# A router of one graph layer: five-tile turns against one stream of tiles

## The edit

The router's turns of five become one stream: VectorE adds a tile, takes the moments of the tile before and aggregates the one before that, and the roots of a set (5, 5, 5, 5, 3 and 2 tiles) come at fixed places in that stream. Transposes have three PSUM banks, products five; TensorE transposes two tiles ahead. GpSimd adds the bias of 15 tiles (two operations each), VectorE of 10. The top two and the gap of their logits are computed at the router's end; its one-hots lie in buffers that are free then. The wait for the row table moves to the end of the dispatch plan's transfers.

```diff
--- before.py
+++ after.py
@@ -538,126 +538,196 @@
         has = ph.sb("has_edges", [P, NODE_TILES])
         aT = ph.sb("sums_T", [P, RING, 2, P])
         tmp = ph.sb("logit_parts", [P, NODE_TILES, E0])
+        top = ph.sb("top8", [P, NODE_TILES, 8])
+        idx = ph.sb("top8_idx", [P, NODE_TILES, 8], U32)
+        idxf = ph.sb("top8_idx_f", [P, NODE_TILES, 8])
+        S.hot1 = S.attn[:, 0:NODE_TILES * E0].rearrange("p (t e) -> p t e", e=E0)
+        S.hot2 = S.kvbd[:, :, :].rearrange("p c n -> p (c n)")[:, 0:NODE_TILES * E0].rearrange(
+            "p (t e) -> p t e", e=E0)
+        ph.for_gathers("table_out")
+        S.table_out = ph["table_out"]
         block = ph.block()
-        fives = [range(k * RING, (k + 1) * RING) for k in range(T5)]
-        ends = lambda k: slice(k * RING, (k + 1) * RING)
+        sizes = (5, 5, 5, 5, 3, 2)
+        first = [sum(sizes[:k]) for k in range(len(sizes) + 1)]
+        sets = [slice(first[k], first[k + 1]) for k in range(len(sizes))]
+        TURN, OUT = 3, 5
+        by_dve = [t for t in range(NODE_TILES) if t % RING in (0, 3)]
+        by_pool = [t for t in range(NODE_TILES) if t not in by_dve]
+        held = ph.sb("bias_where_edges", [P, 2, D + E0])
 
         @block.sync
         def _(sp):
             sp.dma_start(br[:, :], bcast(A["br"])).then_inc(ph["bias_in"], 16)
-            for k in range(T5):
-                sp.wait_ge(ph["normed"], RING * (k + 1))
-                sp.dma_start(S.xn_dram[k * RING * P:(k + 1) * RING * P, :].rearrange("(t p) d -> p t d", p=P),
-                             S.QF[:, ends(k), :]).then_inc(ph["table_out"], 16)
-            sp.wait_ge(ph["table_out"], 16 * T5)
+            for k in range(len(sizes)):
+                a, b = first[k], first[k + 1]
+                sp.wait_ge(ph["normed"], b)
+                sp.dma_start(S.xn_dram[a * P:b * P, :].rearrange("(t p) d -> p t d", p=P),
+                             S.QF[:, a:b, :]).then_inc(S.table_out, 16)
+            S.tables = 16 * len(sizes)
+            sp.wait_ge(ph["bias_in"], 16)
+
+        @block.gpsimd
+        def _(pool):
+            g = nc.gpsimd
+            pool.wait_ge(ph["has_done"], 1)
+            for i, t in enumerate(by_pool):
+                g.tensor_scalar(held[:, i % 2, :], S.bvx[:, :], has[:, t:t + 1], None, ALU.mult
+                                ).then_inc(ph["bias_held"], 1)
+                pool.wait_ge(ph["bias_held"], i + 1)
+                g.tensor_tensor(S.Xw[:, t, :], S.Xw[:, t, :], held[:, i % 2, :], ALU.add
+                                ).then_inc(ph["pool_bias"], 1)
+                pool.wait_ge(ph["pool_bias"], i + 1)
 
         @block.vector
         def _(dve):
             v, own = nc.vector, Own(dve, ph["dve_own"])
             inv = S.inv_sum
+            v.tensor_scalar(has[:, :], S.acc[:, :, D], 0.0, None, ALU.is_gt).then_inc(ph["has_done"], 1)
             own(v.tensor_scalar_max(inv[:, :], S.acc[:, :, D], 1e-30))
-            own(v.tensor_scalar(has[:, :], S.acc[:, :, D], 0.0, None, ALU.is_gt))
             own.wait()
             own(v.reciprocal(inv[:, :], inv[:, :]))
             own.wait()
 
-            def bias(k):
-                for t in fives[k]:
-                    own(v.scalar_tensor_tensor(S.Xw[:, t, :], S.bvx[:, :], has[:, t:t + 1], S.Xw[:, t, :],
-                                               ALU.mult, ALU.add))
-
-            def add(k):
-                own.wait()
-                for t in fives[k]:
-                    dve.wait_ge(ph["p_psum"], t + 1)
-                    v.scalar_tensor_tensor(S.Xw[:, t, :], S.ps[:, 2 + t % 2, 0:D + E0], inv[:, t:t + 1], S.Xw[:, t, :],
-                                           ALU.mult, ALU.add).then_inc(ph["x_added"], 1)
-
-            def norms(k):
-                for t in fives[k]:
-                    dve.wait_ge(ph["x_added"], t + 1)
-                    own(v.bn_stats(stats[:, t, :], S.X[:, t, :]))
-                own.wait()
-                for t in fives[k]:
-                    own(v.bn_aggr(mv[:, t, :], stats[:, t, :]))
-                own.wait()
-                own(v.tensor_scalar_add(rs[:, 0, ends(k)], mv[:, ends(k), 1], 1e-5))
-                own(v.tensor_scalar(rs[:, 1, ends(k)], mv[:, ends(k), 1], 1.0 + 1e-5, 1e-10, ALU.mult, ALU.add))
-                own.wait()
-                dve.sem_inc(ph["eps_done"], 1)
-
-            def scales(k):
+            def bias(t):
+                v.scalar_tensor_tensor(S.Xw[:, t, :], S.bvx[:, :], has[:, t:t + 1], S.Xw[:, t, :],
+                                       ALU.mult, ALU.add).then_inc(ph["dve_bias"], 1)
+
+            def add(t):
+                if t in by_pool:
+                    dve.wait_ge(ph["pool_bias"], by_pool.index(t) + 1)
+                else:
+                    dve.wait_ge(ph["dve_bias"], by_dve.index(t) + 1)
+                dve.wait_ge(ph["p_psum"], t + 1)
+                v.scalar_tensor_tensor(S.Xw[:, t, :], S.ps[:, TURN + t % OUT, 0:D + E0], inv[:, t:t + 1],
+                                       S.Xw[:, t, :], ALU.mult, ALU.add).then_inc(ph["x_added"], 1)
+
+            def moments(t):
+                dve.wait_ge(ph["x_added"], t + 1)
+                v.bn_stats(stats[:, t, :], S.X[:, t, :]).then_inc(ph["stats_done"], 1)
+
+            def joined(t):
+                dve.wait_ge(ph["stats_done"], t + 1)
+                v.bn_aggr(mv[:, t, :], stats[:, t, :]).then_inc(ph["joined"], 1)
+
+            def roots(k):
+                dve.wait_ge(ph["joined"], first[k + 1])
+                v.tensor_scalar_add(rs[:, 0, sets[k]], mv[:, sets[k], 1], 1e-5).then_inc(ph["eps_done"], 1)
+                v.tensor_scalar(rs[:, 1, sets[k]], mv[:, sets[k], 1], 1.0 + 1e-5, 1e-10, ALU.mult,
+                                ALU.add).then_inc(ph["eps_done"], 1)
+
+            def inverse(k):
                 dve.wait_ge(ph["sqrt_done"], k + 1)
-                own(v.reciprocal(rs[:, :, ends(k)], rs[:, :, ends(k)]))
-                own.wait()
-                v.scalar_tensor_tensor(shift[:, ends(k)], mv[:, ends(k), 0], -1.0, rs[:, 1, ends(k)],
+                v.reciprocal(rs[:, :, sets[k]], rs[:, :, sets[k]]).then_inc(ph["inverted"], 1)
+
+            def shifts(k):
+                dve.wait_ge(ph["inverted"], k + 1)
+                v.scalar_tensor_tensor(shift[:, sets[k]], mv[:, sets[k], 0], -1.0, rs[:, 1, sets[k]],
                                        ALU.mult, ALU.mult).then_inc(ph["scales_done"], 1)
-
-            bias(0)
-            for k in range(T5 + 1):
-                if k < T5:
-                    add(k)
-                if k + 1 < T5:
-                    bias(k + 1)
-                if k >= 1:
-                    scales(k - 1)
-                if k < T5:
-                    norms(k)
+            last = len(sizes) - 1
+            dve.wait_ge(ph["has_done"], 1)
+            for t in by_dve[0:2]:
+                bias(t)
+            for i in range(NODE_TILES + 1):
+                if i < NODE_TILES:
+                    add(i)
+                if i + RING in by_dve:
+                    bias(i + RING)
+                if 1 <= i:
+                    moments(i - 1)
+                if 2 <= i:
+                    joined(i - 2)
+                for k in range(last):
+                    if i == first[k + 1] + 2:
+                        roots(k)
+                    if i == first[k + 1] + 4:
+                        inverse(k)
+                    if i == first[k + 1] + 5:
+                        shifts(k)
+            joined(NODE_TILES - 1)
+            inverse(last - 1)
+            roots(last)
+            shifts(last - 1)
             wide = lambda x: x.unsqueeze(2).broadcast_to([P, NODE_TILES, E0])
             per_tile = lambda x: x.unsqueeze(1).broadcast_to([P, NODE_TILES, E0])
             own(v.tensor_tensor(tmp[:, :, :], wide(mv[:, :, 0]), per_tile(S.sWr[:, :]), ALU.mult))
+            inverse(last)
             own.wait()
             own(v.tensor_tensor(tmp[:, :, :], S.Xw[:, :, D:], tmp[:, :, :], ALU.subtract))
+            shifts(last)
             own.wait()
             own(v.tensor_tensor(tmp[:, :, :], tmp[:, :, :], wide(rs[:, 0, :]), ALU.mult))
             dve.wait_ge(ph["bias_in"], 16)
             own.wait()
             own(v.tensor_tensor(S.logits[:, :, :], tmp[:, :, :], per_tile(br[:, :]), ALU.add))
+            own.wait()
+            top_two(nc, own, S.logits, top, idx, idxf, S.hot1, S.hot2, S.iota_row, E0)
+            own(v.tensor_tensor(S.w2[:, :], top[:, :, 1], top[:, :, 0], ALU.subtract))
             own.wait()
 
         @block.scalar
         def _(act):
             a = nc.scalar
-            for k in range(T5 + 1):
-                if k < T5:
-                    for t in fives[k]:
-                        act.wait_ge(ph["aT_psum"], t + 1)
-                        if t >= RING:
-                            act.wait_ge(ph["p_psum"], t + 1 - RING)
-                        a.activation(aT[:, t % RING, :, :], S.ps[:, t % 2, 0:D].rearrange("p (c n) -> p c n", c=2),
```

(71 more changed lines are left out.)

## The program it belongs to

```python
attn = ex / s[dst]
out = segment_sum(h[src] * attn[:, None], dst)        # h = x @ Wv + bv
...
logits = xt @ Wr + br                                  # (nodes, 8)
top_p, top_idx = top_k(softmax(logits), 2)
weights = top_p / top_p.sum(axis=-1, keepdims=True)
xn = (xt - mu) * rsqrt(var + 1e-5)                     # xt: rows after a layer norm of their own
h = gelu((xn * ln_g + ln_b) @ W1 + b1);  y = h @ W2 + b2
out = (weights[:, :, None] * y_of_the_two_experts).sum(axis=1)
```

## Baseline

| what | value |
|---|---|
| time, median of 3 (lowest to highest) | 2126.06 us (2123.64 to 2131.29) |
| the profiled execution: its time / its span | 2130.09 us / 2128.1 us |
| busy: TensorE, VectorE, ScalarE, GpSimd | 84%, 61%, 52%, 43% |
| router: first transpose / first add of a product / last add / logits done | 655.22 / 658.38 / 714.25 / 720.15 us |
| dispatch plan: first instruction / last instruction of VectorE | 724.53 / 765.94 us |
| granted TensorE clock, 675 to 685 us / 685 to 695 us / 735 to 760 us | 0.66 / 0.78 / 0.50 |

### One profiled run, no edit

How to read it: one execution, slowest core, us unless ns; L and a number is a source line. 1 busy time by engine, 2 the same in 40 slices (tenths; PEclk the granted TensorE clock), 3 DMA queues, 4 the chain that set the end, 5 groups by cost and what they waited for, 6 DMA issues and landing times. The chain is left out here.

```text
span 2128.1 us, 37666 instructions
## 1 busy us (share of the span) xinstructions
PE 1791.1 (84%) x9655; PEld 1458.3 (69%) x9656; DVE 1292.0 (61%) x4816; ACT 1099.6 (52%) x3121; POOL 922.7 (43%) x1028
## 2 busy tenths in 40 slices
PE   4788888777787379999999576899999999867998
PEld 3456665666654279999999455777777777656886
DVE  6568886777776641111111397999999999964211
ACT  2366667777774212333333232566777777744332
POOL 0757777766640011111111454776777777400000
PEclk8799997899988669999999798999999999978998
DMA  5645555444430545555555433554555555300000
GB/s 143 159 105 144 130 134 131 130 110 119 117 82 13 180 144 189 180 175 191 178 175 192 97 104 92 133 145 121 130 131 134 131 127 131 77 8 6 18 18 21
DMA packets 144184, 252.63 MB, mean 119 GB/s; under 512 B 36642, under 2 KB 98904, under 8 KB 143896
## 3 DMA queue, kind: packets, MB, share of 16 engines
q0 software_dynamic: 45408, 124.48, 23.0%
q1 hardware_dynamic: 89444, 118.58, 18.6%
q10 hardware_dynamic: 9172, 7.75, 1.1%
HBM read 229.87 MB, written 20.85 MB: 118 GB/s over the span
## 5 line engine op out<-in xcount | busy, mean ns | idle before, releaser
L1585 POOL DMA_INDIRECT re_mix_sum_xn_of_sources<-h_table,src_by_step x420 | 404.7, 964 | 210.4 <-issue 97.8
L2457 POOL DMA_INDIRECT _and_layer_el_of_sources<-el_table,src_by_step x420 | 400.0, 952 | 170.2 <-issue 92.2
L2115 PE MATMUL ps<-re_mix_sum_xn_of_sources,_mix_sum_weighted_onehot 128*128 128x257 f32 x840 | 284.0, 438 | 22.2 <-DVE edge_sums L1829 18.3
L3018 PE MATMUL ps<-_and_layer_el_of_sources,ance_and_weighted_onehot 128*128 128x257 f32 x840 | 259.4, 396 | 33.2 <-DVE xn_then_edge_sums L2815 31.7
L2984 PE MATMUL ps<-combine_and_layer_er,e_and_layer_dst_onehot_T 128*128 x840 | 257.8, 391 | 19.3 <-DMA _and_layer_el_of_sources<-el_table,src_by_step 12.6
L944 ACT ACTIVATE experts_hidden_T<-ps,experts_g_b_b 128x128 f32<-128x128 f32 x448 | 127.7, 367 | 271.0 <-PE ps L987 270.9
L1829 DVE TENSOR_TENSOR edge_sums<-edge_sums,ps 128x257 f32 x399 | 165.3, 414 | 110.4 <-PE ps L2115 83.1
L987 PEld LDWEIGHTS ps<-experts_xe_T,experts_expert_w 128*128 128x128 f32 x1792 | 211.3, 194 | 6.3 <-DVE experts_xe_T L910 2.3
L987 PE MATMUL ps<-experts_xe_T,experts_expert_w 128*128 128x128 f32 x1792 | 211.8, 277 | 2.9 <-DVE experts_xe_T L910 1.9
L998 PE MATMUL ps<-expert_w,experts_hidden_T 128*128 x896 | 202.8, 380 | 0.8 <-DVE experts_y_rows L918 0.8
L3018 PEld LDWEIGHTS ps<-_and_layer_el_of_sources,ance_and_weighted_onehot 128*128 128x128 f32 x840 | 154.5, 194 | 69.2 <-DVE xn_then_edge_sums L2815 44.6
(11 more groups left out here) (453 smaller groups left out, 3138.0 us busy)
## 6 DMA issues: line engine op xcount, KB each, us to landing
experts_expert_w<-in_eW SPq DMA_DIRECT2D x56, 1024.0 KB, 5.0
score_mix_sum_rel_bcast<-rel_by_step_rows SPq DMA_DIRECT2D x84, 160.0 KB, 3.3
bine_and_layer_rel_bcast<-rel_by_step_rows SPq DMA_DIRECT2D x105, 128.0 KB
expert_w<-in_eW SPq DMA_DIRECT2D x8, 1024.0 KB, 10.7
y_by_slot<-experts_y_rows ACTq DMA_DIRECT2D x56, 128.0 KB, 1.7
re_mix_sum_xn_of_sources<-h_table,src_by_step POOLq DMA_INDIRECT x420, 2.9
_and_layer_el_of_sources<-el_table,src_by_step POOLq DMA_INDIRECT x420, 2.9
h_table<-xn_and_x SPq DMA_DIRECT2D x5, 642.5 KB
```

The lines of the kernel that those rows point to most:

```text
L1585: nc.gpsimd.indirect_dma_start(got[:, g % LANES, j, :], None, S.htab_dram, bass.IndirectOffsetOnAxis(ap=S.srcX[:, g * GROUP + j:g * GROUP ...
L2115: mm(ps[:, sums_bank(m), 0:D + 1], hotw[:, g % 2, j, :], got[:, g % LANES, j, :], start=True, stop=True).then_inc(ph["sums_psum"], 1)
L2457: nc.gpsimd.indirect_dma_start(got[:, g % LANES, j, :], None, S.eltab_dram, bass.IndirectOffsetOnAxis(ap=S.srcX[:, g * FOUR + j:g * FOUR + ...
L3018: mm(ps[:, sums_bank(m), 0:D + 1], hotw[:, g % 2, j, :], got[:, g % LANES, j, :], start=True, stop=True).then_inc(ph["sums_psum"], 1)
```

## Forecast, written ahead of the run

The router was bound by engines waiting in turns; one stream at 1.2 us a tile, the tail and the shorter table wait save 28.5 us, the table load costs 0.8, about 27 us on the path: 2100 us, 2089 to 2112.

## Timing with the edit

Run time went down by 1.2%.

| what | before | after |
|---|---|---|
| time, median of 4 (lowest to highest) | 2128.21 us (2123.64 to 2131.29) | 2102.06 us (2098.84 to 2107.09) |
| ratio after / before, 95% interval | | 0.9881 [0.9851, 0.9911] |
| span of the profiled execution | 2128.1 us | 2097.1 us |
| router: first transpose to start of the last add | 655.22 to 714.25: 59.0 us | 650.33 to 683.74: 33.4 us |
| from there to the end of the logits | 5.9 us | 6.1 us |

The four stretches follow each other without a hole, so their sum says where the time went: 25.6 us in the router's stream, 4.4 us in top two and phase end, 1.4 us given back in the dispatch plan, 0.2 us in the tail. That is 28.5 us; the medians differ by 26.2 us.

What follows compares the result with a forecast made beforehand.

Steps and rivals of the forecast that it cites:

- the engines waited for each other in turns: In the router, no engine was full; engines waited in turns of five tiles, 65 us for 25 tiles.
- The stream: In the router, VectorE as one stream takes 1.2 us a tile, 24 more tiles after the first add in 29 us.
- ScalarE's waits: In the router's stream, waits for ScalarE at the first sets add about 2 us.
- The first add: At the router's start, VectorE's first add comes after 3.2 us.
- The tail: After the router's last add, five norms, two roots and the logits take 5.5 us.
- moved top two and gap: The top two and the gap are only moved to the router's end and still take 6.5 us.
- the phase's end: At the block's end, VectorE's wait for the row table falls from 4.44 us to about 1.
- The exponential's table load: Behind the router, this load, hidden before, costs 0.8 us.
- GpSimd's cost: In the router, both GpSimd bias operations take 1.2 us a tile, 3.6 us for three tiles within VectorE's 6 us.
- half clock: In the rival, stalls leave TensorE at half clock and the router takes its old 65 us.
- The rival that GpSimd would hold up VectorE at the memory port: GpSimd's router biases hold up both engines or come late: router 65 us, kernel 2128 us; within 0.09, slower 0.03.

## Review

### Why the prediction was right, and where a term was off

The main cause of the measured outcome is the order in which VectorE and ScalarE do their work in the router. With the stream's order and the moved top two, but the banks and biases of before, the kernel took 2102.04 us, as with the whole change (2102.06 us, 0.9881 of before). With the extra banks and GpSimd's biases alone, in the old turns of five, it took 2119.58 us, where the kernel before took 2129.34 beside it. Both engines' orders are needed: from the router's first instruction to the start of the last add the 25 tiles took 59.0 us with both engines in turns, 50.4 with only ScalarE's norms moved a turn later, 50.9 with only VectorE in stream order and 35.4 with both in stream order. Moving the top two and the wait for the row table, with the router's turns left alone, gave 3.0 us between the end of the logits and the end of the dispatch plan.

Point by point:

- That the engines waited for each other in turns, and that no engine was full, was right. TensorE's waits for ScalarE's copies fell from 17.0 us to 4.0.
- The stream was put at 1.2 us a tile, 29 us for 24 tiles, and 2 us for ScalarE's waits, 31 in all; measured were 31.3 us from the first add to the last. That it fits so well is partly luck: undisturbed tiles came 1.15 us apart (ten of them in 11.5 us), and TensorE's waits for ScalarE's copies were 4.0 us. The first add came 2.1 us behind the start, not 3.2: two biases stood ahead of it on VectorE and not five. With five and TensorE at full clock it came 2.8 us behind, in the run in which only the top two and the wait were moved.
- The tail, from the last add to the end of the logits, was put at 5.5 us and took 6.1; moved top two and gap at 6.5, and they took 6.5; the phase's end at 1, and VectorE stood 0.5 us.
- The exponential's table load, no longer hidden, was put at 0.8 us. This term was wrong: the exponential was done 0.04 us before VectorE had ended the operation ahead of its use, so the load cost 0.08 us at most. In its place VectorE stood 0.78 us for a mask that GpSimd makes at the start of the dispatch plan, and that the top two had hidden before; the sum had no term for it. That both are 0.8 us is luck.
- GpSimd's cost was mis-sized. The estimate by the width of a copy was 1.2 us for a tile's two operations. They took 0.94 and 0.74 us as a rule, and with their waits a tile took 1.87 us; 15 tiles took 29 of the stream's 33 us. It was so near to VectorE's pace that an add waited for it once, 0.38 us. The step did no harm, and those biases gave little: with all of them on VectorE, and two banks each, the launch took the same time and the stream 2.0 us more.
- The prediction named half clock only in its rival and gave it no part in the gain. With idle products in TensorE's stalls, and nothing else changed, the stream took 51.3 us and not 59.0: 7.7 us are the clock's. Of the two levels, 1.2 and 2.4 GHz, the stretches before show a mixture (0.75), the one after only the upper (1.00). The Trainium skill's TensorE: Matmul & The Clock Gate, section HAM oscillation — how this bites in real kernels, describes waits between bursts of products that make each burst begin at the lower clock. By that, the trace agrees at both ends: behind a wait of 5.57 us a tile's product took 2.13 us, behind one of 1.31 us it took 1.16. Behind the one wait of 3.36 us in the kernel before, the first product still took 1.19 us, and only the next one 1.97.
- The rival that GpSimd would hold up VectorE at the memory port did not come to bear: the few operations that became longer lost 0.2 to 0.3 us each.

In sum 27 us were forecast and 28.5 us measured over the stretch that was changed, 26.2 us in the medians. About 1.4 of the 28.5 us go with the granted clock at the router's start, 0.79 in the profiled execution before and 1.00 after, and are not shown to come from the change.

### What to carry to other kernels

When three or four engines hand tiles on, look at what each one has queued ahead of the operation that the next engine waits for; a set of work done in a row on one engine can stop all, and freeing one engine can move the wait to the next (with ScalarE's norms a turn later, TensorE's waits for VectorE rose from 3.4 to 12.2 us), so change both orders and then ask whether buffers or a helper engine still bring anything. Price a stall with its clock: filling it with idle products, without touching the order, gave 7.7 us of 25.6. A first operation of the next phase can move behind work that hides a transfer, but see what it hid itself: here a mask of GpSimd's came into the open, and its 0.8 us are more than half of the 1.4 that went back out of 4.4 gained. The exponential's table load, which looks like the culprit, ran beside that wait.

### What the runs showed of the hardware

GpSimd's operation on one tensor with a scalar per partition was slower than its addition of two tensors of the same size. By group in the kernel after (busy us, mean ns):

```profile
L574 POOL TENSOR_SCALAR router_bias_where_edges<-b_v_and_router,router_has_edges 128x264 f32<-128x264 f32 x15 | 14.9, 994 | 35.9 <-DVE router_has_edges L585 34.5
L577 POOL TENSOR_TENSOR x<-x,router_bias_where_edges 128x264 f32<-128x264 f32 x15 | 11.6, 770 | 1.3
```

VectorE does both in one operation in 0.48 us, and five in a row took 2.10 us.

Where one of VectorE's biases (two operands in SBUF) and an operation of GpSimd met, one of them became longer in most cases. Timeline of the kernel after:

```profile
656.22 0.49 DVE L592 SCALAR_TENSOR_TENSOR x<-b_v_and_router,router_has_edges,x 128x264 f32<-128x264 f32 x1
656.32 1.19 POOL L574 TENSOR_SCALAR router_bias_where_edges<-b_v_and_router,router_has_edges 128x264 f32<-128x264 f32 x1
...
661.60 0.74 POOL L577 TENSOR_TENSOR x<-x,router_bias_where_edges 128x264 f32<-128x264 f32 x1
...
661.85 0.78 DVE L592 SCALAR_TENSOR_TENSOR x<-b_v_and_router,router_has_edges,x 128x264 f32<-128x264 f32 x1
...
668.29 0.94 POOL L574 TENSOR_SCALAR router_bias_where_edges<-b_v_and_router,router_has_edges 128x264 f32<-128x264 f32 x1
...
668.90 0.48 DVE L592 SCALAR_TENSOR_TENSOR x<-b_v_and_router,router_has_edges,x 128x264 f32<-128x264 f32 x1
```

GpSimd's multiplication at 656.32 us began 0.10 us behind a bias of VectorE and took 1.19 us, not 0.94; the bias at 661.85 us met an addition under way and took 0.78 us, not 0.48. The Trainium skill's SBUF — State Buffer, section SBUF: two separate sides, says that the pair of ports these two engines share is locked for a whole instruction by the one that starts first, and that a VectorE operation with two SBUF inputs needs it. The trace agrees in direction in these two cases: the later operation lost 0.25 and 0.30 us, while the earlier one ran on for 0.39 and 0.49. It does not agree in the last: that bias began 0.61 us into GpSimd's 0.94 us and took its usual 0.48. Two more biases, begun 0.30 and 0.32 us into such a multiplication, took their usual time too. Spans on GpSimd are rough in such a profile, so this is left open.
